# Local attention of two layers with keys on partitions, in one pipeline with its q, k and v products

### What is the reference?

```python
def _layer(x, wqkv, qs, ksc, wo, ...):        # x: 2048 tokens x 1024; 8 heads of 64
    h = shift_token(x)                        # upper half of the channels one token later
    q, k, v = split(h @ wqkv, 3)              # 1024 x 1536
    q = l2norm(q) * qs
    k = l2norm(k) * ksc
    q, k = rotary_xpos(q, k)                  # q*cos*s + rotate_half(q)*sin*s; k with 1/s
    # windows of 512: queries of one window see it and the one before
    sim = (8 * q) @ k.T
    mask = (i < j) | (i > j + 512)            # causal, at most 512 back
    o = softmax(where(mask, -max, sim)) @ v
    x = x + o @ wo
    ...                                       # layer norm, gated feed-forward
```

### What was edited?

The two stages of each layer become one of 16 steps (and three to drain it). Step s makes one tile of k and one of q (128 channels, two heads, by 512 tokens) and one tile of v, and at the same time takes the scores of tile s-2 and the values of tile s-3. Scores have keys on partitions and 512 queries along the free axis, two heads in the two halves of a PSUM tile of 1024 columns, in five units for each tile (four in the first window). The exponential's bias is one number for all rows, worked out from the largest absolute q and k scale, and not each row's extreme. Masks are products with 0 and 1 after the exponential, on VectorE; there are no transposes; the sums over keys come from a second group of matmuls against ones, and their inverse is Exp(-Ln(sum)) on ScalarE. The norm is also by Ln and Exp, for all 128 partitions. Working buffers lie in the tiles of x, so that x is first stored to DRAM (all of it in the first layer, the upper half in the second) and its upper half is read back in the output projection. The rotation's cosine products are added in PSUM by TensorE. The diff's core (the parts taken out stand in the code above; blank lines are left out):

```diff
-        with ExitStack() as ev:
-            V = [c.local(ev, f"{P}V{t}", (128, 520), BF16) for t in range(NTT)]
-            stage_qkv_rotary(c, P, L, hsh, u, V, gbc, bbc, b2c, b1c)
-            stage_window_attention(c, P, V)
+        stage_qkv_attention(c, P, L, hsh, u, gbc, bbc, b2c, b1c)
         out_proj_ln_ffn(c, P, L, hsh, u, gbc, bbc, b2c, b1c)
...
+    def units(a):
+        nb = a // 4
+        if nb == 0:
+            return [(0, [(0, 0, 512)]), (128, [(1, 128, 512)]), (256, [(2, 256, 512)]), (384, [(3, 384, 512)])]
+        k0 = 4 * nb
+        return [(0, [(k0, 0, 512)]), (0, [(k0 - 1, 0, 512)]),
+                (0, [(k0 - 4, 0, 128), (k0 + 1, 128, 512)]),
+                (0, [(k0 - 2, 0, 384), (k0 + 3, 384, 512)]),
+                (0, [(k0 - 3, 0, 256), (k0 + 2, 256, 512)])]
+    def mask_span(a, i):
+        if a // 4 == 0:
+            return 128 * i, 128, 128
+        return ((0, 128, 128), (384, 0, 128), (0, 0, 256), (256, 0, 256), (128, 0, 256))[i]
+    def n_before(a):
+        return 4 * min(a, 4) + 5 * max(a - 4, 0)
+    ring = {}
+    for s in range(NSTEP + 4):
+        if 0 <= s - 3 < NSTEP:
+            ring["z", s - 3] = len(ring)
+        if s < NSTEP:
+            for n in (2 * s, 2 * s + 1):
+                ring["ss", n] = len(ring)
+                ring["rot", n] = len(ring)
+    ring_use = {r: k for k, r in ring.items()}
+    bank_use = {("v", 0): 0}
+    for s in range(NSTEP):
+        for key in (("qk", 2 * s), ("qk", 2 * s + 1), ("v", s + 1)):
+            if key != ("v", NSTEP):
+                bank_use[key] = len(bank_use)
+    bank_at = {r: k for k, r in bank_use.items()}
...
+        T1 = [hb[0][:], hb[1][:]]
+        T2 = [hb[2][:], hb[3][:]]
+        V = [loc(f"V{t}", (128, 512)) for t in range(NTT)]
...
+        x4, x5, x6, x7 = (xr[j][:].bitcast(BF16) for j in range(4, 8))
+        Pt = [x4[:, 1024 * k:1024 * (k + 1)] for k in range(4)] + [x5[:, 1024 * k:1024 * (k + 1)] for k in range(4)] + \
+             [x6[:, 1024 * k:1024 * (k + 1)] for k in range(2)]
+        Qr = [x6[:, 2048 + 512 * k:2560 + 512 * k] for k in range(4)]
+        rawb = [x7[:, 512 * k:512 * (k + 1)] for k in range(2)]
+        sqb = [x7[:, 1024 + 512 * k:1536 + 512 * k] for k in range(2)]
+        t1 = [x7[:, 2048 + 512 * k:2560 + 512 * k] for k in range(2)]
+        t2 = [x7[:, 3072 + 512 * k:3584 + 512 * k] for k in range(2)]
         w2 = [[u[2 * k + d // 2][:, 1024 * (d % 2):1024 * (d % 2 + 1)] for d in range(4)] for k in range(2)]
+        S = [pm[:, 0:1024], pm[:, 1024:2048]]
+        pvp = pb[:, 0:512]
+        acc = pb[:, 512:1024]
+        rg = [pb[:, 1024:1536], pb[:, 1536:2048]]
+        def qk_tile(n):
+            s = n // 2
+            if n % 2 == 0:
+                return hb[4 + s % 4][:, blk(s // 4)]
+            return Qr[s % 4]
...
+                if L == 0:
+                    for j in range(NDT):
+                        q.dma_start(out=bass.AP(dram["sc_xspill"].tensor, j * 128 * T, [[T, 128], [1, T]]),
+                                    in_=xr[j][:, 0:T]).then_inc(c.x_spill, 16)
+                else:
+                    for j in range(4):
+                        q.dma_start(out=bass.AP(dram["sc_x1"].tensor, j * 128 * T, [[T, 128], [1, T]]),
+                                    in_=xr[4 + j][:, 0:T]).then_inc(spilled, 16)
...
+                def wait_bank(key):
+                    r = bank_use[key]
+                    if r:
+                        kind, n = bank_at[r - 1]
+                        if kind == "v":
+                            q.wait_ge(v_ev, n + 1)
+                        else:
+                            q.wait_ge(raw, n + 1)
+                def wait_ring(key):
+                    r = ring[key]
+                    if r >= 2:
+                        kind, n = ring_use[r - 2]
+                        if kind == "z":
+                            q.wait_ge(z_ln, n + 1)
+                        elif kind == "ss":
+                            q.wait_ge(ss_ln, n + 1)
+                        else:
+                            q.wait_ge(qk_out, n + 1)
+                    return rg[r % 2]
+                def product(n):
+                    s, side = n // 2, n % 2
+                    nb, d4 = s // 4, s % 4
+                    if nb == 0:
+                        q.wait_ge(w_in[d4], 32)
+                    wait_bank(("qk", n))
+                    for d in range(NDT):
+                        t = q.matmul(acc, w2[side][d4][:, d * 128:(d + 1) * 128], hsh[d][:, blk(nb)],
+                                     start=(d == 0), stop=(d == NDT - 1))
+                    t.then_inc(prod)
+                def v_product(tt):
+                    wait_bank(("v", tt))
+                    for d in range(NDT):
+                        t = q.matmul(acc, hsh[d][:, tt * 128:(tt + 1) * 128], wv[:, d * 512:(d + 1) * 512],
+                                     start=(d == 0), stop=(d == NDT - 1))
+                    t.then_inc(prod)
+                def norm_and_turn(n):
+                    o = wait_ring(("ss", n))
+                    q.wait_ge(sq, n + 1)
+                    q.matmul(o, onesb[:], sqb[n % 2], start=True, stop=True).then_inc(ss_mm)
+                    o = wait_ring(("rot", n))
+                    q.wait_ge(t12, n + 1)
+                    q.matmul(o, c.identb[:], t1[n % 2], start=True, stop=False)
+                    q.matmul(o, rotm[:], t2[n % 2], start=False, stop=True).then_inc(rot)
+                def scores(a, i):
+                    n = n_before(a) + i
+                    d4 = a % 4
+                    if i == 0:
+                        q.wait_ge(qk_out, 2 * a + 2)
+                    if n >= 2:
+                        q.wait_ge(p_exp, n - 1)
+                    o = S[n % 2]
+                    for kt, c0, c1 in units(a)[i][1]:
+                        for h in range(2):
+                            r = slice(64 * h, 64 * h + 64)
+                            t = q.matmul(o[:, 512 * h + c0:512 * h + c1], hb[4 + d4][r, 128 * kt:128 * (kt + 1)],
+                                         Qr[a % 4][r, c0:c1], start=True, stop=True)
+                    t.then_inc(sc_mm)
+                def values(p):
+                    nb, d4 = p // 4, p % 4
+                    n1 = n_before(p + 1)
+                    segs = [(i, kt, c0, c1) for i, (_, ks) in enumerate(units(p)) for kt, c0, c1 in ks]
+                    q.wait_ge(p_mask, n1)
+                    q.wait_ge(v_ev, 4 * nb + 4)
+                    if p:
+                        q.wait_ge(o_out, p)
+                    for k, (i, kt, c0, c1) in enumerate(segs):
+                        for h in range(2):
+                            t = q.matmul(pvp[64 * h:64 * h + 64, c0:c1], V[kt][:, 128 * d4 + 64 * h:128 * d4 + 64 * h + 64],
+                                         Pt[5 * (p % 2) + i][:, 512 * h + c0:512 * h + c1],
+                                         start=(k == 0), stop=(k == len(segs) - 1))
+                    t.then_inc(pv_mm)
+                    o = wait_ring(("z", p))
+                    for k, (i, kt, c0, c1) in enumerate(segs):
+                        for h in range(2):
+                            t = q.matmul(o[64 * h:64 * h + 64, c0:c1], ones64[:],
+                                         Pt[5 * (p % 2) + i][:, 512 * h + c0:512 * h + c1],
+                                         start=(k == 0), stop=(k == len(segs) - 1))
+                    t.then_inc(z_mm)
+                q.wait_ge(shift_ok, 1)
+                q.wait_ge(hsh_ok, 1)
+                q.wait_ge(small_in, 64)
+                q.wait_ge(w_in[4], 16)
+                v_product(0)
+                for s in range(NSTEP + 3):
+                    a, p = s - 2, s - 3
+                    on, att = s < NSTEP, 0 <= a < NSTEP
+                    if att:
+                        scores(a, 0)
+                    if on:
+                        product(2 * s)
+                    if att:
+                        scores(a, 1)
+                    if 0 <= p:
+                        values(p)
+                    if on:
+                        product(2 * s + 1)
+                    if att:
+                        scores(a, 2)
+                    if on:
+                        norm_and_turn(2 * s)
+                        if s + 1 < NSTEP:
+                            v_product(s + 1)
+                    if att:
+                        scores(a, 3)
+                    if on:
+                        norm_and_turn(2 * s + 1)
+                    if att and len(units(a)) > 4:
+                        scores(a, 4)
+            @block.scalar
+            def _(q):
+                def copy_raw(n):
+                    q.wait_ge(prod, bank_use["qk", n] + 1)
+                    if n >= 2:
+                        q.wait_ge(t12, n - 1)
+                    q.activation(out=rawb[n % 2], in_=acc, func=AF.Copy).then_inc(raw)
+                def norm_ln(n):
+                    q.wait_ge(ss_mm, n + 1)
```

(188 more changed lines are left out.)

274 lines of the change are left out of this document (24 added, 250 removed).

### Where does the old version spend its time?

The page is one execution under the profiler, slowest core; times in us unless marked ns, Lnnn a source line. Parts: engine busy times, 40 slices in busy tenths (PEclk is TensorE's granted clock), DMA queues, the critical chain, the costliest instruction groups (busy, mean ns, idle before and its releaser), DMA issues. The chain is left out here.

```text
span 5525.0 us, 50177 instructions; the slowest of 8 cores (5486.1 to 5525.0 us)
## 1 busy us (share of the span) xinstructions
PE 3612.3 (65%) x16755; PEld 1578.7 (29%) x16755; DVE 2274.4 (41%) x3164; ACT 1249.0 (23%) x1705; POOL 410.2 (7%) x462
## 2 busy tenths in 40 slices
PE   4333641723978888858367775599867776399963
PEld 2111200201334444422112442244312443144311
DVE  4776555551344444432633334411243334511126
ACT  2111000001346666640113330011022431011000
POOL 0000000020000000000210000010110000011001
PEclk9666765866988898879666556799967556699976
DMA  5110001014145555540210000343310000243311
GB/s 96 12 12 6 0 0 8 0 13 99 77 112 145 133 155 134 143 115 3 39 61 1 1 1 8 31 39 28 48 17 0 1 1 8 22 39 32 31 61 61
DMA packets 361873, 247.67 MB, mean 45 GB/s; under 512 B 233068, under 2 KB 336365, under 8 KB 356221
## 3 DMA queue, kind: packets, MB, share of 16 engines
q0 software_dynamic: 178720, 88.95, 12.3%
q1 hardware_dynamic: 182910, 155.52, 9.9%
HBM read 218.64 MB, written 86.58 MB: 55 GB/s over the span
## 5 line engine op out<-in xcount | busy, mean ns | idle before, releaser
L1054 ACT ACTIVATE xb<-pm 128x1024 bf16<-128x1024 f32 x512 | 506.7, 1022 | 163.3 <-PE pm L914 85.8
L1561 DVE TENSOR_REDUCE l_mn<-pm 128x1 f32<-128x640 f32 (+4 forms) x256 | 189.6, 741 | 448.0 <-PE pm L1511 443.4
L150 PE MATMUL pm<-xb,wj 128*128 128x512 bf16 x512 | 139.4, 440 | 282.8 <-ACT U L168 260.4
L1603 ACT ACTIVATE l_Pb<-pm,l_mn 128x640 bf16<-128x640 f32 (+4 forms) x256 | 186.0, 727 | 401.2 <-DVE l_mn L1561 396.8
L1518 PE MATMUL pb<-identb,l_Pb 128*128 128x128 bf16 x1120 | 164.2, 306 | 156.9 <-ACT l_PT L1611 97.9
L914 PE MATMUL pm<-Qs,KL 65*128 65x512 bf16 (+3 forms) x640 | 204.9, 380 | 84.6 <-ACT Pn L1047 84.2
L1788 PE MATMUL pm<-xb,l_w1b 128*128 128x512 bf16 (+1 forms) x704 | 182.7, 382 | 109.4 <-DMA l_w1b<-l1f_w 109.4
L346 ACT ACT_TABLE_LOAD x4 | 5.1, 1283 | 1101.6 <-DVE ln1rowB L332 388.8
L623 PE MATMUL pm<-xb,w 128*128 128x512 bf16 x512 | 125.3, 389 | 150.9 <-DMA bmc<-b_out 84.3
L912 PE MATMUL pm<-Qs,KR 65*128 65x512 bf16 (+3 forms) x576 | 185.2, 382 | 17.6 <-ACT Pn L1047 17.2
L1788 PE MATMUL pm<-l_u,l_w1b 128*128 128x512 bf16 (+1 forms) x704 | 182.3, 382 | 0.0
(11 more groups left out here) (358 smaller groups left out, 6984.4 us busy)
## 6 DMA issues: line engine op xcount, KB each, us to landing
sc_qre<-qst SPq DMA_DIRECT2D x128, 256.0 KB, 4.4
xr<-sc_qre SPq DMA_DIRECT2D x64, 512.0 KB, 4.6
l_w1b<-l1f_w POOLq DMA_DIRECT2D x84, 256.0 KB, 4.2
sc_e<-Pn SPq DMA_DIRECT2D x64, 256.0 KB, 2.8
xr<-sc_zi POOLq DMA_DIRECT2D x32, 512.0 KB, 6.7
sc_xspill<-xr SPq DMA_DIRECT2D x12, 1024.0 KB, 12.9
l_w2s<-l1f_w POOLq DMA_DIRECT2D x16, 672.0 KB, 7.0
xin<-x SPq DMA_DIRECT2D x16, 512.0 KB, 3.7
```

The lines of the kernel that those rows point to most:

```text
L150: t = q.matmul(ps[:, blk(nb)], w[:, qi * D + d * 128:qi * D + (d + 1) * 128], xb[d][:, blk(nb)], start=(d == 0), stop=(d == NDT - 1))
L1054: q.activation(out=a_tile(g, 2 * u, 0, 1024), in_=SB[n % 2], func=AF.Exp).then_inc(p_exp)
L1561: q.tensor_reduce(out=mn[:, n % 4:n % 4 + 1].rearrange("p (a o) -> p a o", a=1), in_=S[n % 2][:, 0:w].rearrange("p (a j) -> p a j", a=1), ...
L1603: q.activation(out=Pb[n % 3][:, 0:w], in_=S[n % 2][:, 0:w], func=AF.Exp, scale=-1.0, bias=mn[:, n % 4:n % 4 + 1]).then_inc(p_exp)
```

### What were the times without the change?

| | us |
|---|---|
| time, median of 3 runs (lowest to highest) | 5603.65 (5505.44 to 5709.4) |
| the profiled execution: its span | 5525.0 |
| first layer, q, k, v and rotation (2719 to 2994) | 275 |
| first layer, attention (2994 to 3336) | 342 |
| first layer, output projection and layer norm (3336 to 3480) | 144 |
| second layer, q, k, v and rotation (4001 to 4275) | 274 |
| second layer, attention (4275 to 4616) | 341 |

### What did the forecast say?

TensorE, if fed, was to set the end: 283 us of pipeline, 30 of start and 15 of drain make 328 us a layer in place of 617. Twice 289 saved from 5525 gives 4950 us, range 4790 to 5180.

### Faster or slower?

The edit saved 11.2% of the run time.

The changed kernel takes 4986.07 us (median of 4 runs, 4868.9 to 5074.83), the kernel before, measured beside it, 5635.34 us (median of 4, 5505.44 to 5709.4). The ratio is 0.888, with a 95% interval of 0.878 to 0.898.

What follows compares the result with a forecast made beforehand.

Steps and rivals of the forecast that it cites:

- The forecast sum: Whole kernel: twice 289 us saved, 578 us, taken from 5525 us, gives 4950 us.
- 289 us: Saving in each layer's q, k, v and attention stages: 328 us in place of 617.
- The row reduction holds the attention: Attention, 342 us a layer: VectorE waits 203.0 us for masked scores, then ScalarE 196.6 us for the row's extreme.
- The products fill the attention's gaps: Merged stage: q, k, v products fill TensorE's gaps in attention; 81% busy at clock 0.88 gives 283 us.
- What held the q, k, v stage: q, k, v stage, 275 us a layer: said only not to fill TensorE, at a granted clock of 0.70.
- 460,800 columns, or 900 matmuls of 512: TensorE's work left per layer: 208 us at 231 ns a matmul, 229 us at clock 0.88.
- So TensorE sets the end: Merged stage: TensorE, if fed, sets its length, 283 us, with waits for exponential, norm and product each step.
- 10 us a step for ScalarE: ScalarE in each of 16 steps: five exponentials of 1.02 us and eight instructions of about 0.6, 160 us in all.
- Start and drain: Ends of each layer's merged stage: 30 us start for the x spill and tables, 15 us drain of three steps.
- The rival, a TensorE that stays at half clock,: Merged stage: work alone 403 us, a layer about 450, total near 5190 us; no separate chance given.

### Why was the prediction right, and where its steps were wrong?

The forecast was 4950 us (4790 to 5180), and 4986 us was measured. It got there partly by errors that cancel. The forecast sum starts from the 5525 us of the profiled execution before, so the number to set beside it is the 4914 us of the one after. Of each layer's stages it took 289 us away, and 315 and 331 us went; that the slowest core came 59 us late to them gave part of this back.

**The main cause of the measured outcome.** Before, both stages were held by chains of waits between engines, and behind these the attention by TensorE's small matmuls at half clock (busy for 236 of 265 us at 0.50 once the chain was out). Taking out the row minimum alone, with everything else as before, cut an attention from 342 to 265 us. Moving one matmul in the order of the q and k products alone cut that stage from 265 to 153 us and the kernel to 0.956 (0.943 to 0.969). Both together brought the kernel from 5516 to about 5140 us, some six tenths of what the full change brings. Most of the rest is the attention with keys on partitions: 139 us against 263 for the old layout with the minimum already out. Running it beside the products saves another 32 us a layer.

**The row reduction holds the attention: right.** The prediction named VectorE's search for each row's extreme between scores and exponential. Left out alone, it saved 77 us of the 342 of an attention.

**The products fill the attention's gaps: the mechanism is there, but it is small.** With the same instructions, but all products ahead of all attention, the kernel still ran at 0.8985 (0.892 to 0.905) of the time before, against 0.888 for the woven form. The stages took 278 and 281 us one after the other, and 246 woven, out of 608 before.

**What held the q, k, v stage was missed.** Of this stage the prediction says only that it doesn't fill TensorE and that its clock is 0.70. TensorE and VectorE took turns, about 8 us a tile, because each product stood behind a matmul that waited for VectorE's last scaling. The new pipeline doesn't have that order, and its products alone take 139 us a layer.

**TensorE's work of a layer, "460,800 columns, or 900 matmuls of 512": 30% too many.** The matmuls of two heads lie on the two halves of the array, for the scores by their rows and for values and sums by their output columns, and run at once: 16 value matmuls of 5120 columns take 1.08 us, half the time of their columns at 2.4 GHz. Counted as pairs it is 353,280 columns, or 690 matmuls of 512; at 231 ns that is 159 us and not 208. With this the prediction's own sum would have come to 217 us for the pipeline and not 283, and with its 15 us of drain to 232, where 246 were measured: the overcount hid that the chain and the drain were priced too low. Ordering values and sums head by head took the group from 2.29 to 3.22 us and the stage from 246 to 254 and 257. The Trainium skill, TensorE: Matmul & The Clock Gate, "Part 3: Packing small matmuls", says that matmuls on different tiles of the array run concurrently; the trace agrees, with the 1.08 us.

**"So TensorE sets the end": the step that failed.** The prediction named the wait for an exponential, a norm and a product, but took it only as a loss of TensorE's share. TensorE was busy for 193 of 246 us, at a clock of 0.93 to 0.94 while the steps ran full. What sets a step is that chain: swapping two of ScalarE's instructions shortened the wait from 2.6 to 1.2 us, the step from 14.5 to 13.2 and the stage from 246 to 223, with no instruction less on any engine. About half of the 23 us is the waiting itself; the rest came with a higher clock, at which TensorE was busy for 178 us in place of 193. The prediction's 10 us a step for ScalarE were about right (10.6 by the timeline's durations: 5 x 1.11 + 6 x 0.60 + 2 x 0.71).

**Start and drain: undersized at 30 and 15 us.** The first layer's first product came 51 us after the first load, the second's 36, since TensorE waits until x is stored. In the first layer the last table had landed by 2796 us, and TensorE began at 2823. The DMA view shows tables, weights and 8 MB of x on their way at once:

```profile
DMA  0000000718999899999999999999999998421111
GB/s 0 0 0 0 0 0 5 53 14 137 146 126 143 232 282 296 308 306 261 230 207 257 314 355 405 415 426 435 412 431 431 431 417 301 132 20 1 1 1 11
...
sc_xspill<-xr SPq DMA_DIRECT2D x8, 1024.0 KB, 24.2
```

That is 2760 to 2830 us, in 40 slices. The drain is 31 us, at a clock of 0.63. And the output projection begins 20 us after the last attention matmul, not 9, since its weights land 13.2 us after their issue and not 4.9, beside 4 MB of x that are read back. With all this the two layers take 317 and 303 us where 328 were forecast: some 50 us less for the pipeline, drain included, and 26 to 41 more for start and weights.

**The rival, a TensorE that stays at half clock,** didn't come true: the clock was 0.93 in the late steps. The Trainium skill, TensorE: Matmul & The Clock Gate, "What's actually happening", has two states, 1.2 and 2.4 GHz, and recent activity decides between them. The rows agree that both levels occur: the products ahead of all attention ran at 0.99, the old attention at 0.50 even with its minimum out.

**What stays open.** How much of the attention's fall from 263 to 139 us is the transposes and mask products left out, how much the pairing of heads, and how much the clock (0.51 against 0.67 to 0.71), was not separated. In the kernel with the minimum left out five transposes of 128 columns take TensorE 0.53 us, so the 560 of an attention some 60 us, an estimate. The 23.5 us at the end and the 58.6 us ahead of the touched stages were not explained.

### What carries over to other kernels?

Before a stage is rewritten, follow one tile through the timeline of all engines: where two engines take turns, moving one instruction behind work that is ready can give a large part of the gain (here 112 us a layer, of some 320). Count matmuls that use half of the array as pairs if neighbours lie on different halves, and keep the two heads in turn. In this pipeline no engine's busy share named the limit (TensorE 80%, ScalarE 66%, VectorE 42%); look for the wait that comes back each step, and move its producer ahead of what nobody waits for.

### What did the runs show of the hardware?

VectorE's addition of two float32 tiles of 128x512 took 1.39 us in the kernel before, where it began 0.3 us into a GpSimd product of 1.15 us that also reads SBUF, and 0.69 to 0.72 us with the matmul moved, where the GpSimd product was over or within 0.2 us of its end. The Trainium skill, SBUF — State Buffer, "Who interferes with whom", says that a VectorE instruction with two SBUF inputs contends with a GpSimd instruction that reads SBUF, and that the port pair they share is an exclusive lock. The trace agrees: GpSimd ends 0.84 us into the addition, and 0.55 us later the addition is done; where GpSimd ends 0.18 us into it, it is done 0.54 us later. The changed kernel has no GpSimd arithmetic in the stage.

In the kernel before, with the row minimum left out and the spreading matmul moved, TensorE was busy for 235 of 263 us of attention at a clock of 0.51, and for 130 of 154 us of products at 0.95. So its busy share was higher where its clock was lower. What kept the clock down in the attention was not tested.
